# Second half of the pixels transposed by DMA as float16 pieces, small steps moved off GpSimd, new order and banks

**Profiler page.** One profiled execution on the slowest core, in us unless ns is written; L12 is line 12 of the kernel. 1 busy time (PEld: TensorE's weight loads), 2 busy tenths in 40 slices (PEclk: granted clock), 3 DMA queues, 4 the chain that ended last, 5 costly groups with the idle time before them and its releaser, 6 DMA issues.

```text
span 221.2 us, 3901 instructions
## 1 busy us (share of the span) xinstructions
PE 196.8 (89%) x1438; PEld 146.6 (66%) x1438; DVE 155.2 (70%) x357; ACT 139.4 (63%) x221; POOL 135.0 (61%) x127
## 2 busy tenths in 40 slices
PE   7758796889999799979998999999987999999991
PEld 2654474566675465654676667489775998897890
DVE  3465253799996469494679798989959788835533
ACT  0572849987369996792459899785294362944600
POOL 4049830962446976969839999996999772302010
PEclk9979699999999999995999999999999999999997
DMA  6991599000000000000000000000002002000112
GB/s 221 299 302 57 128 318 381 12 0 3 0 3 0 0 1 3 0 0 0 3 1 0 4 0 0 0 3 0 3 0 64 13 0 73 3 0 3 36 39 73
DMA packets 6178, 11.32 MB, mean 51 GB/s; under 512 B 525, under 2 KB 4976, under 8 KB 6160
## 3 DMA queue, kind: packets, MB, share of 16 engines
q1 hardware_dynamic: 5920, 11.01, 16.0%
q10 hardware_dynamic: 240, 0.06, 0.2%
HBM read 9.47 MB, written 1.61 MB: 50 GB/s over the span
## 4 chain that ended last, share of the span: by engine, by line
PE 46%; POOL 23%; DVE 9%; DMA 8%; issue 6%; ACT 4%; ACTq 2%; SPq 1%; DVEq 0%; POOLq 0%
PE pair L1385 10%; PE pair L1514 10%; PE pair L1325 6%; PE pair L1493 5%; DMA kvg<-n_L_attn_pos_phases_dram 4%; DMA aw_f<-in_L_attn_Wk_dram 4%; PE pair L1504 4%; PE pair L1336 3%; POOL arena L473 3%; POOL arena L466 3%; POOL arena L480 3%; PE pair L1477 2%; DVE st L958 2%; PE pair L1342 2%; POOL zve L501 2%
## 5 line engine op out<-in xcount | busy, mean ns | idle before, releaser
L1385 PE MATMUL pair<-x_h,aw_h 128*128 128x392 f16 x88 | 30.4, 346 | 3.5 <-DVE kvg L1046 2.5
L1057 DVE TENSOR_TENSOR_SCAN arena<-inside,arena 128x784 f32<-128x784 f32 x16 | 31.0, 1960 | 1.7 <-PE pair L1336 1.7
L1385 PE MATMUL pair<-x_l,aw_h 128*128 128x392 f16 x88 | 30.5, 346 | 0.0
L1385 PE MATMUL pair<-x_h,aw_l 128*128 128x392 f16 x88 | 30.4, 345 | 0.0
L1514 PE MATMUL pair<-dnT,arena 128*98 128x256 f16 x256 | 29.7, 273 | 0.1
L1514 PEld LDWEIGHTS pair<-dnT,arena 128*98 128x98 f16 x256 | 27.9, 124 | 0.7 <-DVE arena L1116 0.5
L1325 PE MATMUL pair<-x_h,tokw_hl 128*128 128x392 f16 x96 | 26.6, 339 | 0.0
L1493 PE MATMUL pair<-x_h,upT 128*128 128x392 f16 x64 | 21.1, 329 | 1.5 <-DVE res L1095 1.5
L759 ACT ACTIVATE pair<-pair 128x784 f32<-128x784 f32 x16 | 13.0, 816 | 14.2 <-PE pair L1493 14.1
L1493 PE MATMUL pair<-x_l,upT 128*128 128x392 f16 x64 | 21.0, 329 | 0.0
L473 POOL TENSOR_TENSOR arena<-arena,table 128x784 f32<-128x784 f32 x8 | 16.5, 2062 | 3.6 <-DVE arena L1057 3.5
(11 more groups left out here) (188 smaller groups left out, 502.4 us busy)
## 6 DMA issues: line engine op xcount, KB each, us to landing
arena<-in_x_dram SPq DMA_DIRECT2D x6, 784.0 KB, 7.1
out_dram<-aw_f SPq DMA_DIRECT2D x8, 196.0 KB
up_f<-in_L_ffn_w_up_dram SPq DMA_DIRECT2D x1, 1024.0 KB, 9.8
dn_f<-in_L_ffn_w_down_dram SPq DMA_DIRECT2D x1, 1024.0 KB, 11.8
tokw_f<-in_L_tok_W_dram SPq DMA_DIRECT2D x1, 768.0 KB, 4.6
aw_f<-in_L_attn_Wg_dram SPq DMA_DIRECT2D x1, 512.0 KB, 7.1
aw_f<-in_L_attn_Wpv_dram SPq DMA_DIRECT2D x1, 256.0 KB, 6.9
aw_f<-in_L_attn_Wk_dram SPq DMA_DIRECT2D x1, 256.0 KB, 8.3
```

Source lines behind the costliest of these rows:

```text
L1057: nc.vector.tensor_tensor_scan(m, inside[:, :], u, 0.0, ALU.mult, ALU.add).then_inc(done, 1)
L1385: ins = mm(images(o), w[:, at:at + 128], v, start=(n == 0), stop=(n == total - 1))
```

**Starting point.**

| what | value |
|---|---|
| median of three runs | 221.79 us (220.66 to 223.87) |
| the profiled execution: its own time, its span | 222.97 us, 221.2 us |
| TensorE matmuls busy | 196.8 us (89%) |
| VectorE, ScalarE, GpSimd busy | 155.2, 139.4, 135.0 us |
| chain that ended last, by engine | PE 46%, POOL 23%, DVE 9%, DMA 8%, issue 6%, ACT 4% |
| x load of 784 KB, from issue to landing (median of six) | 7.1 us |
| pixel sort of 112 x 1792 on VectorE, GpSimd, ScalarE, each | 1.09, 1.67, 1.70 us |
| x transposes on TensorE, 84 of 112 x 112 | 11.4 us busy |
| phase reduction on GpSimd, first to last step | 14.04 to 21.85 us |
| last embed of the second half ends | 65.6 us |
| TensorE's granted clock, 10 to 30 us / 30 to 50 us | 0.83 / 1.00 of full speed |

**Reference program.**

```python
h = patchify(x) @ W.T + b                          # 32 x 49 x 768 -> 256
x1 = layernorm(h)
pos_cos, pos_sin = cos(phases[:49]), sin(phases[:49])
pv = x1 @ Wpv + bpv
pos_ret = (pos_cos*cumsum(pos_cos*pv) + pos_sin*cumsum(pos_sin*pv)) / 16
key = tanh(x1 @ Wk + bk) * pi
gates = sigmoid(gelu(concat(x1, shift(x1)) @ Wg1 + bg1) @ Wg2 + bg2)
kv = (x1 @ Wkv + bkv) * gates
kv_ret = (cos(key)*cumsum(shift(cos(key))*kv) + sin(key)*cumsum(shift(sin(key))*kv)) \
         / (sqrt(max(cumsum(gates), 1)) * 16)
bw = softmax(gelu(x1 @ Wb1 + bb1) @ Wb2 + bb2)
z = layernorm(bw[0]*pos_ret + bw[1]*kv_ret) * ln_g + ln_b
h = h + x1 + z @ Wo + bo
x2 = layernorm(h)
g = gelu(rms_norm(x2) @ ternary(w_up).T)           # 256 -> 1024
out = h + rms_norm(g) @ ternary(w_down).T          # 1024 -> 256
```

**Modification.** Five things change together.

- The second half of the pixels is no longer sorted, transposed on TensorE and evicted. Once `x_pat` of a channel has been transposed for the first half, ScalarE writes the float16 heads of the second half into the lower half of its bytes, in patch order, and VectorE the float16 rests into the upper half; SyncE then issues two DMA transposes per channel, straight into `x_h` and `x_l`, on the queue that also loads the weights. The heads' transpose waits until groups 0 and 1 have been embedded from these chunks. The second half's embeds wait for both transposes of their channel.
- The phases are loaded as 98 x 128 instead of 49 x 256 and reduced on VectorE in fewer steps; the table takes two transposes instead of four.
- The softmax denominators go from GpSimd to VectorE (sum) and ScalarE (scaled square); the scaling and the added constant of the last root go into `gmask` and a sum on VectorE.
- The ternary thresholds of the two weights are found one after the other instead of together.
- `z_T` lies over `up_f` instead of `dn_f`, and the order of the calls on all engines and the places in PSUM are new.

Of the order, TensorE's list up to the second half's embeds is shown; the rest of the lists and the table of PSUM places are left out.

```diff
+        def pixel_pieces(c, i):
+            return x_pat[c][0:PAIR, i * PIX // 2:(i + 1) * PIX // 2].bitcast(F16)
+
+        def piece_pixels(c, i, k):
+            n = PIX // PH
+            return pixel_pieces(c, i)[:, k * n:(k + 1) * n].rearrange("r (w p q) -> r w p q", w=SIDE, p=PATCH // PH)
+
+        def half_pixels(c, k):
+            n = PIX // PH
...
+            for c in range(C):
+                for piece, ready, count, dst in ((0, x_sorted[c], 2, x_h), (1, x_split[c], 1, x_l)):
+                    sp.wait_ge(ready, count)
+                    if piece == 0:
+                        sp.wait_ge(embedded[0], PH * (c + 1))
+                        sp.wait_ge(embedded[1], PH * (c + 1))
+                    sp.dma_start_transpose(dst[:, PH * c:PH * (c + 1), :].rearrange("p k (w r) -> p (k w) r", w=SIDE),
+                                           pixel_pieces(c, piece)).then_inc(x_flipped[c], 16)
...
-            nc.gpsimd.tensor_copy(gmask[:, 0, :], ident[0:TT, 0:TT]).then_inc(consts_done, 1)
-            nc.gpsimd.tensor_scalar(gmask[:, 1, :], ident[0:TT, 0:TT], 2.0, None, ALU.mult).then_inc(consts_done, 1)
+            nc.gpsimd.tensor_scalar(gmask[:, 0, :], ident[0:TT, 0:TT], 1.0 / F, None, ALU.mult).then_inc(consts_done, 1)
+            nc.gpsimd.tensor_scalar(gmask[:, 1, :], ident[0:TT, 0:TT], 2.0 / F, None, ALU.mult).then_inc(consts_done, 1)
...
-                if half > 0:
-                    pool.wait_ge(xT_in_psum, 2 * PH * (c + 1))
                 nc.gpsimd.tensor_copy(patch_pixels(c), row_pixels(c)).then_inc(x_sorted[c], 1)
-
-            def reduce_phases():
-                pool.wait_ge(ph_loaded, 16)
-                chained(nc.gpsimd.tensor_scalar(ph_k[:, :], ph[:, :], 0.5 / PI, ROUND_MAGIC, ALU.mult, ALU.add))
-                chained(nc.gpsimd.tensor_scalar(ph_k[:, :], ph_k[:, :], ROUND_MAGIC, None, ALU.subtract))
-                for part in TWO_PI_PARTS:
-                    chained(nc.gpsimd.tensor_scalar(ph_abs[:, :], ph_k[:, :], -part, None, ALU.mult))
-                    chained(nc.gpsimd.tensor_tensor(ph[:, :], ph[:, :], ph_abs[:, :], ALU.add))
-                nc.gpsimd.tensor_scalar(ph[:, :], ph[:, :], PI_BELOW, -PI_BELOW, ALU.min, ALU.max).then_inc(ph_reduced, 1)
 
...
                 if g == 0:
-                    pool.wait_ge(xT_in_psum, 4 * KC)
+                    for c in range(C):
+                        pool.wait_ge(x_flipped[c], 32)
...
-            def denominators(g):
-                pool.wait_ge(expo_done, g + 1)
-                chained(nc.gpsimd.tensor_tensor(denom[:, g, :], expo[:, g, 0, :], expo[:, g, 1, :], ALU.add))
-                chained(nc.gpsimd.tensor_tensor(denom[:, g, :], denom[:, g, :], denom[:, g, :], ALU.mult))
-                nc.gpsimd.tensor_scalar(denom[:, g, :], denom[:, g, :], D * LN_EPS * WSCALE * WSCALE, None,
-                                        ALU.mult).then_inc(denom_done, 1)
-
             def pow_z(g):
                 pool.wait_ge(zmv_done, g + 1)
                 chained(nc.gpsimd.tensor_scalar(zve[:, g, :], zmv[:, g, :, 1], WSCALE * WSCALE, None, ALU.mult))
-                pool.wait_ge(denom_done, g + 1)
-                chained(nc.gpsimd.tensor_tensor(zve[:, g, :], zve[:, g, :], denom[:, g, :], ALU.add))
+                pool.wait_ge(denom2_done, g + 1)
+                chained(nc.gpsimd.tensor_tensor(zve[:, g, :], zve[:, g, :], denom2[:, g, :], ALU.add))
...
             def pow_ss(g):
                 pool.wait_ge(ss_done, g + 1)
-                chained(nc.gpsimd.tensor_tensor(sr[:, g, :], ss[:, g, :], p_half[:, :, 0], ALU.pow))
-                nc.gpsimd.tensor_scalar(sr[:, g, :], sr[:, g, :], F ** -0.5, RMS_EPS, ALU.mult, ALU.add).then_inc(sr_done, 1)
-
...
-            act.dma_start(ph[:, :], phases[0:L, :]).then_inc(ph_loaded, 16)
+            for m in range(DH):
+                act.dma_start(ph[m * L:(m + 1) * L, :], phases[0:L, m * 128:(m + 1) * 128]).then_inc(ph_loaded, 16)
...
                 for b in range(2):
                     act.wait_ge(xT_in_psum, 2 * n + b + 1)
-                    if half > 0 and b == 0:
-                        act.wait_ge(embedded[0], j + 1)
-                        act.wait_ge(embedded[1], j + 1)
                     nc.scalar.activation(x_h[:, j, x_part(b)], X_AT[n][:, b, 0:x_cols(b)], ACT.Copy).then_inc(x_head, 1)
 
             def sort_pixels(half, c):
                 act.wait_ge(x_loaded[c], 16 * (half + 1))
-                if half > 0:
-                    act.wait_ge(xT_in_psum, 2 * PH * (c + 1))
                 nc.scalar.activation(patch_pixels(c), row_pixels(c), ACT.Copy).then_inc(x_sorted[c], 1)
+
+            def pixel_heads(c):
+                act.wait_ge(x_loaded[c], 32)
+                act.wait_ge(xT_in_psum, 2 * PH * (c + 1))
+                for k in range(PH):
+                    ins = nc.scalar.activation(piece_pixels(c, 0, k), half_pixels(c, k), ACT.Copy)
+                ins.then_inc(x_sorted[c], 1)
...
+            def denominator_squares(g):
+                act.wait_ge(denom_done, g + 1)
+                nc.scalar.activation(denom2[:, g, :], denom[:, g, :], ACT.Square,
+                                     scale=(D * LN_EPS) ** 0.5 * WSCALE).then_inc(denom2_done, 1)
...
+            def reduce_phases():
+                dve.wait_ge(ph_loaded, 16 * DH)
+                chained(nc.vector.tensor_scalar(ph_k[:, :], ph[:, :], 0.5 / PI, ROUND_MAGIC, ALU.mult, ALU.add))
+                chained(nc.vector.tensor_scalar(ph_k[:, :], ph_k[:, :], ROUND_MAGIC, None, ALU.subtract))
+                for part in TWO_PI_PARTS:
+                    chained(nc.vector.scalar_tensor_tensor(out=ph[:, :], in0=ph_k[:, :], scalar=-part, in1=ph[:, :],
+                                                           op0=ALU.mult, op1=ALU.add))
+                nc.vector.tensor_scalar(ph[:, :], ph[:, :], PI_BELOW, -PI_BELOW, ALU.min, ALU.max).then_inc(ph_reduced, 1)
...
-                if half > 0:
-                    dve.wait_ge(xT_in_psum, 2 * PH * (c + 1))
                 nc.vector.tensor_copy(patch_pixels(c), row_pixels(c)).then_inc(x_sorted[c], 1)
+
+            def pixel_rests(c):
+                dve.wait_ge(x_sorted[c], 2)
+                for k in range(PH):
+                    ins = nc.vector.tensor_tensor(piece_pixels(c, 1, k), half_pixels(c, k), piece_pixels(c, 0, k), ALU.subtract)
+                ins.then_inc(x_split[c], 1)
...
-            def thresholds():
-                dve.wait_ge(thr_in_psum, 1)
-                chained(nc.vector.tensor_reduce(thr_sum[:, :], THR_AT[:, 0:8].rearrange("p (n k) -> p n k", k=4),
-                                                mybir.AxisListType.X, ALU.add))
-
-                nc.vector.tensor_scalar(thr[:, 0:2], thr_sum[:, :], 0.5 / (F * D), None, ALU.mult)
-                nc.vector.tensor_scalar(thr[:, 2:4], thr_sum[:, :], -0.5 / (F * D), None, ALU.mult).then_inc(thr_done, 1)
+            def thresholds(n):
+                dve.wait_ge(thr_in_psum, n + 1)
+                chained(nc.vector.tensor_reduce(thr_sum[:, n:n + 1], THR_AT[n][:, 0:4], mybir.AxisListType.X, ALU.add))
+                nc.vector.tensor_scalar(thr[:, n:n + 1], thr_sum[:, n:n + 1], 0.5 / (F * D), None, ALU.mult)
+                nc.vector.tensor_scalar(thr[:, 2 + n:3 + n], thr_sum[:, n:n + 1], -0.5 / (F * D), None,
+                                        ALU.mult).then_inc(thr_done, 1)
 
             def ternary_below(n):
                 w = (up_f, dn_f)[n]
-                dve.wait_ge(thr_done, 1)
...
+            def denominators(g):
+                dve.wait_ge(expo_done, g + 1)
+                nc.vector.tensor_reduce(denom[:, g, :], expo[:, g, :, :].rearrange("p c t -> p t c"), mybir.AxisListType.X,
+                                        ALU.add).then_inc(denom_done, 1)
...
                 dve.wait_ge(sr_done, g + 1)
-                nc.vector.reciprocal(sf[:, g, :], sr[:, g, :]).then_inc(sf_done, 1)
+                chained(nc.vector.tensor_reduce(sf[:, g, :], sr[:, g, :, :], mybir.AxisListType.X, ALU.add))
+                nc.vector.reciprocal(sf[:, g, :], sf[:, g, :]).then_inc(sf_done, 1)
...
                 half, side = g // 2, g % 2
-                pe.wait_ge(x_rest, 2 * (half * KC + j) + 2)
+                if half == 0:
+                    pe.wait_ge(x_rest, 2 * j + 2)
+                else:
+                    pe.wait_ge(x_flipped[j // PH], 32)
...
             def phase_tables():
                 pe.wait_ge(ph_cs_done, 1)
                 for a in range(2):
-                    for m in range(DH):
-                        k = (a * DH + m) * L
-                        ins = nc.tensor.transpose(TABLE_AT[:, k:k + L], ph_cs[:, a, m * 128:(m + 1) * 128], ident[0:L, 0:L])
+                    ins = nc.tensor.transpose(TABLE_AT[:, a * TT:(a + 1) * TT], ph_cs[:, a, :], ident[0:TT, 0:TT])
...
-            def weight_means():
-                pe.wait_ge(abs_sum_done, 8)
```

(208 more changed lines are left out.)

351 lines of the change are left out of this document (156 added, 195 removed).

**After the run.** The edit saved 3.5% of the run time.

The changed kernel takes 214.12 us, median of four runs (213.35 to 214.7), where the kernel before took 221.43 us beside it: a ratio of 0.9649, 95% interval 0.9564 to 0.9734. The profiled execution spans 212.9 us against 221.2 us. These two differ by 8.3 us and the medians by 7.3 us, as the profiled execution of the kernel before was one of its longer ones.

A forecast was written before the change was run, and what follows sets the result against it. Between 14 and 65 us TensorE was taken to be held by what feeds it, through GpSimd's phases and pixel sort. Sum: 221.8 - 4.7 - 2.6 + 3 - 1.5 = 216 us, range 209 to 226.

The forecast's parts named there:

- TensorE's transposes, 4.7 us: Second half's transposes on TensorE: six groups of seven on the chain, removed, taking about 4.7 us off the time.
- Idle ahead of the second half: TensorE's early idle, 2.5 us in the window from 20 us and 2.1 us in the next; 2.6 us taken back.
- a stall of 3 us for the DMA transposes: Ahead of the second half's embeds: TensorE waits for the DMA transposes, adding 3 us to the time.
- The DMA transposes, 3 to 4 us each: Six transposes of 0.4 MB through one queue behind 3.7 MB of weights, estimated at 3 to 4 us per transpose.
- The way to the other side: Transposes take 8 us each, one by one; channel 2 lands near 75 us, kernel 232 us; slower by over 2%: 0.22.
- The softmax denominators off GpSimd: Later groups: GpSimd loses some 2 us per group, but TensorE is fully busy around it, so only 1.5 us counted.
- Splits of the second half's pixels in place of their evictions: VectorE and ScalarE lose evictions of 6.2 and 5.4 us but get six splits costing about as much again.

**Why the prediction was right, and which steps of it were off.**

**The time.** 216 us were forecast with a range of 209 to 226 us; 214.1 us were measured, 3.5% faster.

**The cause.** The gain (7.3 us by the medians, 8.3 us between the two profiled executions) comes from getting group 2 of the images into its layer norm 6.6 us earlier (its first transposes start at 56.1 instead of 62.6 us of the span) and from 1.8 us behind that point. It takes three things together: the second half's transposes and evictions gone from TensorE, VectorE and ScalarE, the phases and denominators off GpSimd, and an order of all engines' lists and PSUM places that uses both. With the second half's transposes put back onto TensorE and the rest of the change kept, the kernel took 222.9 us, a ratio of 1.0026 to the kernel before: all the gain lost. With the phases and denominators put back on GpSimd it took 219.5 us, 0.9919. With the two parts but the order of the kernel before it took 225.1 us, 1.0102, and each part alone in that order 221.5 us. The parts don't add up; each is worth something only beside the others. One reservation stays: in the run with TensorE's transposes put back, the places of their evictions in the lists were chosen by hand, and ScalarE's sums of the weights ended 11.1 us later (50.6 instead of 39.5 us), so how much of its loss is due to the transposes and how much to these places isn't shown. The clock didn't make the gain: its mean was 0.963 in both profiled executions.

**TensorE's transposes, 4.7 us, counted in full.** The prediction took them off the time as they stood in the chain, six groups at 0.67 to 0.89 us, of which this is the longest there:

```profile
49.80 0.89 PE pair L1313 x7
```

As a rule this step failed, though the sum came out. Leaving them out with the order of the kernel before changed the time by nothing (ratio 0.9998). Where the freed time went in that run was not taken apart. With both parts in that order TensorE waited, between 20 us and group 2's first transposes, 5.4 us for VectorE's rests of the first half's pixels, 3.2 us for evictions of h and 1.2 us for a residual, and it was granted less clock (0.92 from 30 to 40 us and 0.91 from 40 to 50 us, where the kernel before had 1.00): freed time turned into waits and slower matmuls. In the changed kernel its busy time fell by 5.7 us, and its list is fed early enough to use that: no gap from 20 to 30 us of the span.

**Idle ahead of the second half, 2.6 us taken back, less a stall of 3 us for the DMA transposes.** The stall was sized well: TensorE waited 3.2 us for them, and without them (the second half embedded from the first half's pixels) the kernel took 211.8 us, 2.4 us less. What else the front gave was sized too low. The sum held 4.7 + 2.6 - 3 = 4.3 us for it, and 6.6 us were measured. Of these, 3.1 us hang on the phases: with phases and denominators back on GpSimd the phases held its pixel sort, for which TensorE waited 4.7 us, and the denominators come only later.

**The DMA transposes, 3 to 4 us each by an estimate.** Issued back to back, the six took from 27.5 us until the last landed at 45.6 us: 3.0 us each. The first two, with weight loads still on the queue, took 4.1 and 3.4 us to issue, the last four 1.5 to 2.6 us. The Trainium skill, in "Advanced Engine Details and Errata", section "X-Bar Transpose (TRN2)", says that such transposes are as fast as plain transfers, at 350 to 400 GB/s. This trace doesn't agree: six of 0.40 MB in 18.1 us are 133 GB/s, and where they follow at 1.98 us each it is 203 GB/s; the measurement decides. The way to the other side, 8 us each one by one and 232 us, didn't come: the first landed only 8.9 us after its issue began, beside the weight loads, but the next ones overlapped it, and none held the queue for more than 4.1 us.

**The softmax denominators off GpSimd, 1.5 us.** Right in size: with denominators and phases back on GpSimd, 158.5 us instead of 156.8 followed group 2's first transposes, so 1.7 us, at the same granted clock (0.98). The reason given, that TensorE is busy around them and they help only a little, fits.

**Splits of the second half's pixels in place of their evictions, about as much again.** As forecast: on VectorE 6.3 us against 6.2 us for half of the evictions before, on ScalarE 5.2 against 5.4 us.

**What was left out.** The prediction put no value on the order and no risk on it. With the lists of the kernel before, or those lists changed by hand in front, the same two parts gave 222.6 to 225.1 us, so the order decides between a gain of 3.5% and a loss of 1%. That loss came with a lower clock (a mean of 0.951 to 0.953 against 0.970 to 0.972 in the kernel before beside it), and how much of it is the clock's was not separated. That 216 us came so near is thus partly luck: a term that is worth nothing by itself was counted in full, and the order, without which there is no gain at all, at nothing.

**What to carry to other kernels.**

Work taken off the busiest engine is worth its time only if what feeds that engine moves up too: in a kernel of fixed lists, ask of every freed microsecond which wait stands behind it, which pair of banks it shares, and which list of another engine holds its release. Judge a part of such a change in the order made for it as well as in the old one, as a part that measures nothing alone can be one without which the whole gain is lost. Read the granted clock behind every gap that such a variant opens. One event that all variants share (here the start of group 2's first transposes, with 156.7 to 159.8 us behind it in all the runs read so) shows faster than busy shares where a gain arose, as long as the clock behind it is compared too.

**What the hardware showed that was not expected.**

- In the changed kernel a DMA transpose of 112 x 1792 float16 from SBUF to SBUF held SyncE's queue 1.5 to 4.1 us, so one queue passed one about every 2 to 3 us, and 4.0 to 8.9 us went by from its issue until each landed.
- Small steps on GpSimd are stretched by long ones on VectorE. With both parts in the order of the kernel before, a product of 98 x 4 elements took 2.33 us while VectorE compared 2048 columns; both ended within 0.1 us of each other, and in the changed kernel the same product, with no such neighbour, took 0.20 us. In the rows, from that first run, L1034 is the comparison and L460 the product:

```profile
53.41 2.35 DVE L1034 SCALAR_TENSOR_TENSOR up_t<-up_f,thr,tokw_f 128x2048 f16<-128x2048 f32 x1
53.49 2.33 POOL L460 TENSOR_TENSOR nmr<-negm,rstd 98x4 f32<-98x4 f32 x1
```

- It goes the other way too: in the changed kernel a step of 98 x 4 elements on VectorE took 2.69 us and ended at 148.95 us of the span (0.16 us in each of the other three groups), while GpSimd's products of 784 columns ran without a gap, one of them ending at 148.93 us. VectorE's running sums, of the same shape in both kernels, rose from 1.96 to 2.27 us each, 5.3 us in all, about half of the rise of its busy time. The Trainium skill, in "GPSIMD Engine Reference", section "1. Specifications", says that GpSimd shares its SBUF interfaces with VectorE, with contention for VectorE instructions of two SBUF inputs (or in a 2-port mode). These rows agree: both inputs of the step of 2.69 us are in SBUF. No run here took the neighbour away by itself.
- A gap of TensorE can cost more than its own length. With both parts, the order of the kernel before and group 3's embeds on a pair of banks of their own, TensorE had 0.6 us of work from 56 to 60 us, and from 60 to 64 us it was granted 0.50 of full speed (1.2 of 2.4 GHz), so eight transposes took 1.92 us instead of 1.04. Not every gap did so: in the changed kernel TensorE had 0.5 us of work from 44 to 46 us, and the clock of the windows behind it stayed at 1.00.
